# Weighing the values one unit behind the exponentials in a causal cross-attention kernel

**Profiler page.** The page is one execution under the profiler, slowest core; times in us unless marked ns, Lnnn a source line. Parts: engine busy times, 40 slices in busy tenths (PEclk is TensorE's granted clock), DMA queues, the critical chain, the costliest instruction groups (busy, mean ns, idle before and its releaser), DMA issues. The chain is left out here.

```text
span 1360.4 us, 22972 instructions
## 1 busy us (share of the span) xinstructions
PE 1213.7 (89%) x8307; PEld 637.8 (47%) x8307; DVE 869.5 (64%) x1371; ACT 707.2 (52%) x1490; POOL 530.2 (39%) x864
## 2 busy tenths in 40 slices
PE   6699998998899999989999998989987899958998
PEld 5234354334435433543443354344323566637887
DVE  4776676776687777768777776777713233325776
ACT  3065655664565656556555655656650354424553
POOL 2413001433135142413424242342441676657771
PEclk9589899998999999999999999999879899978999
DMA  3881755636055233505423450542030998843552
GB/s 112 104 256 27 149 123 184 131 51 199 1 73 102 76 48 59 144 1 71 98 82 44 62 144 2 71 91 74 13 128 31 362 287 262 260 151 105 178 179 86
DMA packets 125327, 157.16 MB, mean 116 GB/s; under 512 B 13248, under 2 KB 105888, under 8 KB 124704
## 3 DMA queue, kind: packets, MB, share of 16 engines
q1 hardware_dynamic: 115184, 129.47, 39.2%
q0 software_dynamic: 9216, 25.18, 6.5%
q10 hardware_dynamic: 816, 1.05, 0.2%
HBM read 59.31 MB, written 58.33 MB: 86 GB/s over the span
## 5 line engine op out<-in xcount | busy, mean ns | idle before, releaser
L661 ACT ACTIVATE shared<-ps_a 128x512 f32<-128x512 f32 (+1 forms) x1020 | 457.9, 521 | 243.3 <-PE ps_a L1064 238.0
L782 DVE TENSOR_REDUCE rowmax<-ps_d 128x1 f32<-128x640 f32 (+3 forms) x512 | 506.3, 1019 | 108.5 <-PE ps_d L1045 102.5
L1064 PE MATMUL ps_a<-qs,ks 98*128 98x512 bf16 (+1 forms) x1020 | 282.8, 351 | 11.5 <-DMA qs<-mrow 5.7
L1042 PE MATMUL ps_d<-ks,qs 96*128 96x512 bf16 x512 | 205.6, 402 | 57.2 <-DVE rowmax L782 41.2
L1082 PE MATMUL ps_o<-shared,v_sb 128*17 128x512 f32 (+3 forms) x2048 | 235.4, 529 | 8.3 <-ACT pv_sb L717 4.7
L1064 PEld LDWEIGHTS ps_a<-qs,ks 98*128 98x128 bf16 x1020 | 78.6, 99 | 218.9 <-ACT shared L661 131.4
L1044 PE MATMUL ps_d<-ks,qs 96*128 96x128 bf16 (+3 forms) x512 | 159.5, 312 | 0.0
L594 POOL TENSOR_TENSOR carrier_p<-half 128x1 f32<-128x1 f32 x128 | 25.1, 196 | 334.4 <-ACT shared L661 334.4
L1045 PE MATMUL ps_d<-maskb,identb 128*128 128x128 bf16 x512 | 116.3, 227 | 0.0
L603 POOL TENSOR_TENSOR work<-rest,work 128x1024 bf16<-128x1024 f32 x24 | 51.1, 2130 | 162.9 <-DVE work L818 162.9
L1420 DVE COPY o_out<-ps 128x512 f32<-128x512 f32 (+1 forms) x71 | 48.8, 688 | 101.1 <-PE ps L1472 94.7
(11 more groups left out here) (172 smaller groups left out, 1674.0 us busy)
## 6 DMA issues: line engine op xcount, KB each, us to landing
ks<-work SPq DMA_DIRECT2D x192, 128.0 KB, 4.6
sorted_in<-zeros SPq DMA_DIRECT2D x8, 2304.0 KB, 11.1
y_in<-sorted_in SPq DMA_DIRECT2D x70, 256.0 KB, 4.0
sorted_out<-o_out SPq DMA_DIRECT2D x70, 256.0 KB, 4.3
qs<-work SPq DMA_DIRECT2D x192, 64.0 KB, 4.3
work<-in_x_dram SPq DMA_DIRECT2D x8, 512.0 KB, 6.2
ctx_in<-in_ctx_dram SPq DMA_DIRECT2D x8, 512.0 KB, 6.2
res<-in_x_dram SPq DMA_DIRECT2D x8, 512.0 KB, 5.3
```

The lines of the kernel that those rows point to most:

```text
L661: act.activation(probs[:, u % 3, h, c:N], a_slot(own, ("e", u, h))[:, c:N], ACT.Exp, scale=SCALE1).then_inc(a_done, 1)
L782: dve.tensor_reduce(rowmax[:, h // HG, t, h % HG:h % HG + 1], s[:, 0:N + P * (t + 1)], AX.X, ALU.max, negate=True).then_inc(d_done, 1)
L1042: pe.matmul(s[:, 0:N], q, ks[0:SK, h, 0:N], start=True, stop=True)
L1064: pe.matmul(s[:, c:N], ks[0:SK + 2, HG * g + h, tiles(jt)], qs[0:SK + 2, HG * g + h, c:N], start=True, stop=True).then_inc(a_full, 1)
```

**Old kernel.**

| | before |
|---|---|
| median of 3 runs | 1362.95 us (1353.64 to 1367.82) |
| profiled execution: own time, span | 1362.39 us, 1360.4 us |
| PE busy | 1213.7 us (89%) |
| DVE busy | 869.5 us (64%) |
| ACT busy | 707.2 us (52%) |
| POOL busy | 530.2 us (39%) |
| mean granted TensorE clock | 0.953 |

**Task.**

```python
xc = concatenate((ctx, layernorm(x)))        # 1024 keys
k, v = split(xc @ Wkv)
dots = einsum('bhid,bhjd->bhij', q, k) * dh ** -0.5
dots = where(j_idx > i_idx + 512, -inf, dots)
attn = softmax(dots)
x = x + einsum('bhij,bhjd->bhid', attn, v) @ Wout + bout
y = layernorm(x)
qf, kf, vf = fff_q(y), fff_k(y), fff_v(y)    # tree routing, 2-layer leaf MLP
x = x + softmax(qf @ kf.T * 256 ** -0.5) @ vf
```

**Change tried.** The values of unit u-1 are weighed in unit u, those of units 30 and 31 both in unit 31. ScalarE's copy of a group's heads moves from its last unit to the first of the next group (the last group's stays), and the turning and dividing of the heads from the second unit of a group to the third.

```diff
-M_AT = 4
+M_AT, TURN_AT = 4, 2
...
-        if u % JT == 1 and u > JT:
+        if u % JT == TURN_AT and u > JT:
...
+                def copy_heads(at, g):
+
+                    act.wait_ge(pv_done, UNITS * at[1] + JT * (g + 1))
+                    if g > 0:
+                        act.wait_ge(d_full, RING_D.count(at, ("oT", g - 1)))
+                    act.activation(pv_sb[:, :], ps_o[:, :], ACT.Copy).then_inc(pv_copied, 1)
+
...
-                        if u % JT == JT - 1:
-                            g = u // JT
-                            act.wait_ge(pv_done, UNITS * b + u + 1)
-                            if g > 0:
-                                act.wait_ge(d_full, RING_D.count(at, ("oT", g - 1)))
-                            act.activation(pv_sb[:, :], ps_o[:, :], ACT.Copy).then_inc(pv_copied, 1)
+                        if u % JT == 0 and u > 0:
+                            copy_heads(at, u // JT - 1)
+                        if u == UNITS - 1:
+                            copy_heads(at, G - 1)
...
                         tiles_here = unit_tiles(u, more)
+                        early = u - 1 in FRONT_AT or u == UNITS - 1
+                        if u == UNITS - 1:
+                            weigh(at, u - 1)
                         for k in range(2):
                             if k == 1 and u - 1 in FRONT_AT:
-                                weigh(at, u)
+                                weigh(at, u - 1)
                             if u + 1 < UNITS or more:
                                 key_scores(at, u + 1, (2 * k, 2 * k + 1))
-                            if k == 1 and u % JT == 1 and u > JT and u - 1 in FRONT_AT:
+                            if k == 1 and u % JT == TURN_AT and u > JT and u - 1 in FRONT_AT:
                                 turn_heads(at, u // JT - 1)
                             for tile in tiles_here[:1] if k == 0 else tiles_here[1:]:
                                 row_scores(at, tile)
-                            if k == 0 and u % JT == 1 and u > JT and u - 1 not in FRONT_AT:
+                            if k == 0 and u % JT == TURN_AT and u > JT and u - 1 not in FRONT_AT:
                                 turn_heads(at, u // JT - 1)
...
-                        if u - 1 not in FRONT_AT:
+                        if u > 0 and not early:
+                            weigh(at, u - 1)
+                        if u == UNITS - 1:
                             weigh(at, u)
```

**Predicted.** TensorE's order of work was taken to bound attention, busy 89% of the span; 1363 - 1.8 (clear wait) - 4.5 (clock) gave 1356.7, taken as 1358 us because the clock may still fall, between 1346 and 1368.

**Effect.** Slower: a run takes 0.93% more time than it did.

The changed kernel takes 1376.43 us (median of 20 runs, 1368.87 to 1383.27) where the kernel before takes 1364.78 (20 runs): a ratio of 1.0093, with a 95% interval of 1.0075 to 1.0111, so about 12 us slower. Its profiled execution took 1376.6 us with a span of 1374.7 and a mean granted clock of 0.947 (before: 1360.4 and 0.953).

The account below looks back on a forecast made before the run.

Parts of the forecast that it names:

- no work is added; only its order shifts: Attention on TensorE: the move adds no work, putting a narrow product in the three-row unit and wider ones in one-row units.
- something to win back in the last sequence: Last sequence, behind the wait for unit 20's clear: if the clock stays up, 9 us at half speed become 4.5.
- its falling elsewhere: Whole kernel: the clock may fall all the same, or elsewhere, so 1358 us was taken instead of the sum 1356.7.
- TensorE's wait for GpSimd's delayed clearing of a tile of exponentials: Last sequence, unit 20: one unit later the product finds the clear nearly done, saving 1.8 of 2.8 us.
- The copy of the heads kept its wait: Attention: the copy of finished heads moves back one unit together with the product and keeps its 4.7 us wait.
- TensorE's waits for ScalarE's exponentials: Attention: exponentials finish while the previous unit runs, the moved product seldom waits, and ScalarE's third probability slot stays free in time.
- The rival: Attention: narrow product and later turning make 41.2 us of row-maxima waits grow by half, clock dips; about 1383 us, chance 0.07.

**Why the prediction was wrong.**

The forecast was 1358 us, between 1346 and 1368, most likely no change; measured were 1376.4 against 1364.8, slower by 0.93% (0.75% to 1.11%).

**The main cause of the slowdown is the later turning of the heads, not the later weighing of the values.** With only the turning moved the kernel took 1376.5 us, a ratio of 1.0082; with only the values moved, 1365.9 us, a ratio of 0.9998. The forecast looked at the product of the values, whose change gave the kernel its name, and had no term for the turning: its step "no work is added; only its order shifts", which put the new order at no cost, is the one that failed. The runs showed 11 to 13 us for it. The order of the users of two PSUM buffers is itself a cost. All eight kernels, as ratios to the kernel before; "filled" means that TensorE repeats a score product six times in the one long wait (1.98 us, in unit 24) that the half clock follows, in sequences 1 to 6:

| | as it is | filled |
|---|---|---|
| kernel before | 1 | 0.9974 |
| only the values later | 0.9998 | 0.9946 |
| only the turning later | 1.0082 | 1.0032 |
| both, the changed kernel | 1.0093 | 1.001 |

The intervals are 0.002 to 0.003 either way.

**How the turning costs.** In part by waits. The turning now stands between the two row tiles of a group's third unit and takes the buffer of the second one, which then waits for the maximum of the first. In unit 18 of a middle sequence that is a 1024 wide maximum of 1.23 us and a wait of 0.53 us; in its old place, unit 17, it was a 768 wide one of 0.96 us and a wait of 0.17 us. Summed over all row maxima that TensorE waits for, the traces have 51.5 us in the kernel before (41.2 + 5.1 + 5.2), 58.6 with only the turning moved (40.9 + 12.5 + 5.2), and 1.5 us more that the turning waits for VectorE's low parts. With the long wait filled, so that the clock stays up there, turning later still cost 8 us on the kernel before and 9 us with the values moved too. In the first of these two comparisons the waits for row maxima grew from 44.8 to 50.7 us over the kernel, and each of four middle sequences at full clock took 0.9 to 1.0 us more. So some two thirds of the 11 to 13 us remain with the clock held up behind unit 24. The edit moves VectorE's dividing of the heads along with the turning; which share is whose stays open.

**The rest is the clock, and it was missed too.** The forecast treated the clock as something to win back in the last sequence, and gave 1.3 us to its falling elsewhere. In the profiled run it was indeed won back there, and lost in five others: 6.8 us at half speed in units 24 and 25 of the third to the seventh sequence. Filling the 1.98 us wait ahead of it took the changed kernel from 1376.4 to 1366.4 us, and the kernel before only from 1364.6 to 1360.7. With only the values moved, and with only the turning moved, the mean clock of the runs was the same 0.951 (0.955 in the kernel before), and the kernels lay over 10 us apart: the mean clock does not tell the two apart. The Trainium skill ("TensorE: Matmul & The Clock Gate", "Part 1: The HAM clock gate (the "warmup" mystery)") says that the granted clock has two levels, half and full, and that the same kernel can meet them differently from run to run. The traces agree on the levels (0.50 and 1.00 in every window that lies within one stretch), and the 20 runs of the changed kernel had mean clocks from 0.945 to 0.953, the slower ones at the lower clock.

**What held, in part by luck.** The last sequence did gain, 6.5 us (91.2 and 84.7) where 6.3 were forecast. TensorE's wait for GpSimd's delayed clearing of a tile of exponentials fell there from 2.81 us to 0.93, 1.9 us where 1.8 were forecast, and the half-speed stretch behind it is gone (mean clock 0.91 before, 1.00 after). But TensorE's idle time in the sequence is the same, 8.2 and 8.1 us: other waits took the place of that one. The gain lies in its busy time (83.0 and 76.6 us), and in that a second half-speed stretch, 6.8 us long, which ended 12 us ahead of the wait and is gone too, has a part, which the forecast did not count. So the sum came out nearly right from other terms than its own. The copy of the heads kept its wait (4.7 and 5.0 us), and TensorE's waits for ScalarE's exponentials did not grow (5.6 and 3.2 us). That moving the values by itself brings little was right in its outcome (0.9998); the filled pairs (0.9946 against 0.9974, 1.001 against 1.0032) make it likely, not shown, that it saves 3 to 4 us and loses them again by the clock.

**The rival was nearly the answer.** The strongest way to slower named the narrow product in the three-row unit, the later turning, earlier meetings with the row maxima and a clock that dips behind them, but at 1383 us, by letting the 41.2 us that row tiles wait for row maxima grow by half; they grew by 5.0 us in the changed kernel. Its chance was too small: 7% for slower by over 1%, and a range that ended at 1368. The 8 to 9 us of the later turning with the clock held up, on the 1364.8 us of the kernel before, are enough to leave such a range.

**What to carry to other kernels.**

When a change moves several things by a step, price each by itself, the small follow-up first: an operation that shares a ring of two buffers with others sets which of them waits for which. The tile ahead of it matters: behind a 768 wide one it cost the next tile a wait of 0.17 us here, and behind a 1024 wide one 0.53 us. And a gain in one stretch of the trace (6.5 us here) is to be weighed against every other stretch that the same edit reorders, here the seven sequences ahead of it.

**What the runs showed of the hardware.**

The same wait, 1.98 us on TensorE behind the same two row tiles, was followed by half clock in all five sequences from the third to the seventh of the changed kernel, and by full clock in the same five of the kernel before, which differs only in the order of work around it. In each of these two traces the state repeats from sequence to sequence: 122.8 to 123.0 us each with the half-speed stretch, 119.5 to 119.7 each without. It need not: with only the turning moved, sequences 3 to 6 had 3.4, 6.8, 3.4 and 0 us at half speed behind that wait, which was 1.98 us long in sequences 4 and 6 alike. What decides was not isolated; that work put into the wait removes the stretch is shown, and so is that it changes nothing where the clock is full anyway (119.5 to 119.7 us with and without). The mean clock of a kernel is a poor guide to its time by itself: the one with only the turning moved and the one with only the values moved, both at 0.951, differed by over 10 us (1376.5 and 1365.9).
